# One-hot rows, routing offsets and the order of late products in a graph network with routed experts

**Profiler page.** How to read it: one execution, slowest core, us unless ns; L and a number is a source line. 1 busy time by engine, 2 the same in 40 slices (tenths; PEclk the granted TensorE clock), 3 DMA queues, 4 the chain that set the end, 5 groups by cost and what they waited for, 6 DMA issues and landing times.

```text
span 248.9 us, 6275 instructions
## 1 busy us (share of the span) xinstructions
PE 237.7 (95%) x1729; PEld 223.0 (90%) x1730; DVE 197.0 (79%) x756; ACT 189.9 (76%) x454; POOL 152.1 (61%) x258
## 2 busy tenths in 40 slices
PE   6989999999999999999999999999999999999990
PEld 5878888888989999999887899999999999999990
DVE  2999999999662899999845164888888888888796
ACT  4589999998456247766877779988888888999560
POOL 5546555556000189778781065887777777777955
PEclk9999999999999999999998999999999999999998
DMA  5997000000000000000000043111111111111112
GB/s 134 351 350 311 1 0 3 0 0 1 3 0 4 0 0 3 0 1 4 0 0 3 0 141 159 45 42 42 42 42 42 42 42 42 42 42 45 42 43 84
DMA packets 10338, 13.37 MB, mean 54 GB/s; under 512 B 936, under 2 KB 9808, under 8 KB 9936
## 3 DMA queue, kind: packets, MB, share of 16 engines
q1 hardware_dynamic: 10320, 13.15, 15.6%
HBM read 8.93 MB, written 4.21 MB: 53 GB/s over the span
## 4 chain that ended last, share of the span: by engine, by line
PE 83%; DVE 8%; POOL 2%; ACT 2%; issue 1%; DMA 1%; POOLq 0%; SPq 0%; DVEq 0%; ACTq 0%
PE psum L1312 81%; PE psum L1478 2%; DMA edges_col_i<-in_edges_col 1%; DVE stats L1167 1%; DVE stats L318 1%; DVE psum L1155 1%; DVE part_sum L1155 1%; POOL rstd L563 1%; ACT hT L750 1%; DVE x_sb L1187 0%; DVE u L858 0%; POOL rstd L294 0%; DVE psum L1179 0%; ACT b_bc L580 0%; DVE w_sel L873 0%
## 5 line engine op out<-in xcount | busy, mean ns | idle before, releaser
L750 ACT ACTIVATE hT<-psum,b_sel 128x256 f32<-128x256 f32 x128 | 50.3, 479 | 14.9 <-PE psum L1312 13.6
L1312 PE MATMUL psum<-w_sb,hT 128*128 x480 | 58.5, 275 | 0.3 <-ACT hT L750 0.3
L1312 PEld LDWEIGHTS psum<-w_sb,hT 128*128 128x128 f32 x480 | 56.1, 192 | 0.6 <-issue 0.5
L1312 PE MATMUL psum<-z_hi,w_sel 128*128 128x256 f32 x256 | 54.8, 298 | 0.0
L294 POOL TENSOR_TENSOR rstd<-var_eps,minus_half 128x4 f32<-128x4 f32 x46 | 48.1, 1046 | 3.6
L1312 PEld LDWEIGHTS psum<-z_hi,w_sel 128*128 128x128 f32 x256 | 43.1, 197 | 0.2
L728 ACT CAST w_sel<-w_parts 128x512 fp32r x64 | 36.7, 640 | 1.1 <-DVE route L1111 1.1
L1312 PE MATMUL psum<-z_lo,w_sel 128*128 128x256 f32 x128 | 36.8, 287 | 0.0
L309 POOL TENSOR_TENSOR minus_mean<-mean_var,minus_one 128x4 f32<-128x4 f32 x29 | 5.8, 200 | 49.6 <-DVE mean_var L324 48.8
L1312 PE MATMUL psum<-spread,b_bc 128*128 128x256 f32 x128 | 30.4, 380 | 0.2 <-issue 0.2
L448 POOL TENSOR_TENSOR z_lo<-edge_sb,z_hi 128x512 fp32r<-128x512 f32 x16 | 20.6, 1289 | 16.2 <-ACT z_hi L680 16.2
(11 more groups left out here) (196 smaller groups left out, 490.2 us busy)
## 6 DMA issues: line engine op xcount, KB each, us to landing
x_sb<-in_x SPq DMA_DIRECT2D x7, 512.0 KB, 8.5
out_y<-x_sb SPq DMA_DIRECT2D x14, 256.0 KB, 2.1
b_bc<-b_hbm SPq DMA_DIRECT2D x1, 1792.0 KB, 6.5
hT<-in_w SPq DMA_DIRECT2D x1, 1024.0 KB, 7.1
w_sb<-in_w SPq DMA_DIRECT2D x1, 1024.0 KB, 9.8
x_sb<-in_x SPq DMA_DIRECT2D x2, 256.0 KB, 3.8
out_y<-x_sb SPq DMA_DIRECT2D x4, 128.0 KB, 1.7
adj_sb<-in_adj SPq DMA_DIRECT2D x1, 256.0 KB, 4.6
```

The lines of the kernel that those rows point to most:

```text
L750: last = nc.scalar.activation(cut(hT, ((s * G + g) * TOP + k) * FC + c, N), banks[2 * g + k][:, c * N:(c + 1) * N], ACT.Gelu, bias=b1_sel[ ...
L1312: return nc.tensor.matmul(out_, lhsT, rhs, start=start, stop=stop)
```

**Starting point.**

| | us |
|---|---|
| median of 3 runs (250.09 to 250.41) | 250.24 |
| profiled execution's own time | 250.84 |
| its span | 248.9 |
| TensorE matmul busy | 237.7 (95%) |
| VectorE busy | 197.0 (79%) |
| ScalarE busy | 189.9 (76%) |
| GpSimd busy | 152.1 (61%) |

**Reference program.**

```python
h = layernorm(x)
Xq, Xv = h @ W_lin.T, h @ W_val.T                      # split into 4 heads
e = einsum('behd,hd->beh', leaky_relu(Xq[:, src] + Xq[:, dst], 0.2), a)
e = e + log(adj[src, dst] + 1e-8)
attn = softmax of e over the edges of each src         # segment max, exp, segment sum
x = x + segment_sum(attn * Xv[:, dst], src) @ W_out.T
u = layernorm(x)
p = softmax(mean(u, axis=1) @ Wr + br)                 # per batch, 8 experts
scale = min(1, capacity / expected_loads)              # loads: p summed over the batches
top_w, top_i = top_k(softmax(p * scale), 2); top_w = softmax(top_w)
y_e = gelu(u @ W1[e] + b1[e]) @ W2[e] + b2[e]          # for the two chosen experts
out = x + layernorm(sum of top_w * y_e + u) * gamma + beta
```

**Patch.**

- Head: the rounded copies of edges_col_f and ones and the two products "placed" go from VectorE to GpSimd; VectorE norms two of the four tiles instead of one in pairs 1 and 2; on TensorE the products of placed stand ahead of the second turn, in place of one filler product.
- Before the softmax: the first graph of the last pair is projected ahead of the adjacency products, and the value rows of pair 7 go behind the logit products.
- Before the routing: VectorE instead of GpSimd scales pair 14.
- Routing: the offsets are turned by a 32 x 32 transpose on VectorE instead of a TensorE product and lie in two partitions, one for each rank, which are read separately; the expected loads are summed from unnormalised exponentials with the reciprocals as weights; the first hidden products wait for the w1 copy of rank 0 alone; the tanh for the weights goes behind the w1 copies; the last copy of turned u goes to VectorE; fillers on TensorE are moved.

The diff, its core (declarations, constants and renumbered waits left out, eight columns of indentation taken off):

```diff
@@ -248,2 +251,6 @@
+def first_act(n):
+
+    return 2 * Z_DVE if isinstance(n, int) and 1 <= n < 3 else Z_DVE
+
 def late_bank(n):
@@ -281,4 +288,9 @@
+    ranked = [load_rank(engine, k, first, graphs) for k in range(TOP)]
+    return [ranked[k][g] for g in range(graphs) for k in range(TOP)]
+
+def load_rank(engine, k, first, graphs):
+
     _, values = nc.values_load_multi_w_load_instructions(
-        offsets_i[0:1, bass.ds(first * TOP, graphs * TOP)], engines=[engine], min_val=0, max_val=(X - 1) * EW,
+        offsets_i[k:k + 1, bass.ds(first, graphs)], engines=[engine], min_val=0, max_val=(X - 1) * EW,
         skip_runtime_bounds_check_because="the offsets are clamped to the table where they are computed")
@@ -286,2 +298,6 @@
+def load_offset(engine, b, k):
+
+    return load_rank(engine, k, b, 1)[0]
+
 W_LIN, W_VAL, W_OUT = (nets_sb[:, n * D:(n + 1) * D] for n in range(3))
@@ -423,4 +440,14 @@
                                 ALU.is_equal).then_inc(hot_ready, 1)
+    def place_rows(k):
+
+        nc.gpsimd.tensor_scalar(cut(placed, k, E), count_row[:], rank[:, k:k + 1], edges_col_f[:, k:k + 1],
+                                ALU.is_equal, ALU.mult).then_inc(placed_ready, 1)
     for i in range(6):
         turn(i, i % 2)
+        if i == 1:
+            nc.gpsimd.tensor_copy(edges_col_r[:], edges_col_f[:]).then_inc(placed_ready, 1)
+            nc.gpsimd.tensor_copy(ones_r[:], ones[:]).then_inc(placed_ready, 1)
+            pool.wait_ge(prep_steps, PREP_RANKED)
+        if 1 <= i <= K:
+            place_rows(i - 1)
@@ -486,6 +513,6 @@
             late_shift(NP - 3)
-    for n in range(NP - 2, NP):
-        late_shift(n)
+            late_shift(NP - 2)
+    late_shift(NP - 1)

-    for n in range(NP - 2, NP):
+    for n in range(NP - 1, NP):
         pool.wait_ge(shift2_ready, n + 1)
@@ -578,3 +605,3 @@
         act.wait_ge(shift1_ready, n + 1)
-        for t in range(Z_DVE, T):
+        for t in range(first_act(n), T):
             last = nc.scalar.activation(cut(z, s * T + t, D), cut(x_sb, n, T * D, t * D, D),
@@ -719,5 +746,2 @@
         copy_late(n)
-    act.wait_ge(routing_steps, RT_BELOW)
-    nc.scalar.activation(route[:, 9 * X:10 * X], route[:, 8 * X:9 * X], ACT.Tanh,
-                         scale=0.5).then_inc(routing_exps, 1)
@@ -733,5 +757,10 @@
     act.wait_ge(routing_steps, RT_OFFSETS)
-    for g in range(G):
-        choose_w1(0, g, load_offsets(ACTIVATION, g, 1))
-    copy_late(NP - 1)
+    for k in range(TOP):
+        chosen = w1_parts[:].rearrange("p (h e) -> p h e", h=2)[:, :, bass.ds(load_offset(ACTIVATION, 0, k), EW)]
+        nc.scalar.copy(cut(w1_sel, k, 2 * EW).rearrange("p (h e) -> p h e", h=2),
+                       chosen).then_inc((w1_first, w1_chosen)[k], 1)
+    choose_w1(0, 1, load_offsets(ACTIVATION, 1, 1))
+    act.wait_ge(routing_steps, RT_BELOW)
+    nc.scalar.activation(route[:, 9 * X:10 * X], route[:, 8 * X:9 * X], ACT.Tanh,
+                         scale=0.5).then_inc(routing_exps, 1)
     act.wait_ge(routing_steps, RT_B1)
@@ -740,5 +769,3 @@
         more = 2 if not isinstance(n, int) else min(NP - 1 - n, 2)
-        if isinstance(n, int) and n == 0:
-            first = load_offsets(ACTIVATION, G, 1)
-        if more:
+        if more and not (isinstance(n, int) and n == 0):
@@ -757,3 +784,4 @@
                 nc.scalar.activation(small[:, 9:10], small[:, 8:9], ACT.Tanh).then_inc(routing_exps, 1)
-                choose_w1(1, 0, first)
+                choose_w1(1, 0, load_offsets(ACTIVATION, G, 1))
+                offsets = load_offsets(ACTIVATION, G + 1, 2)
             elif g == 0 and more:
@@ -767,2 +795,3 @@
         turn(n, n)
+    act.wait_ge(uT_last, 1)
     with act.Fori(1, NP // 2 - 1) as j:
@@ -816,3 +845,3 @@
         dve.wait_ge(scale_ready, n + 1)
-        normed(cut(z, s, T * D), cut(x_sb, n, T * D), s, range(Z_DVE), z_dve_ready)
+        normed(cut(z, s, T * D), cut(x_sb, n, T * D), s, range(first_act(n)), z_dve_ready)
@@ -894,9 +923,2 @@
     low_half(1, 1)
-    chain(nc.vector.tensor_copy(edges_col_r[:], edges_col_f[:]), prep_steps, prep, False)
-    chain(nc.vector.tensor_copy(ones_r[:], ones[:]), prep_steps, prep, False)
-    for k in range(K):
-        chain(nc.vector.tensor_scalar(cut(placed, k, E), count_row[:], rank[:, k:k + 1],
-                                      edges_col_f[:, k:k + 1], ALU.is_equal, ALU.mult),
-              prep_steps, prep, False)
-    assert prep[0] == PREP_PLACED
     statistics(cut(x_sb, 3, T * D), 1)
@@ -1049,3 +1071,4 @@
         x1_means(n)
-    scaled(NP - 3, slot(NP - 3), T)
+    for n in range(NP - 3, NP - 1):
+        scaled(n, slot(n), T)
     dve.wait_ge(usum_ready, 1)
@@ -1079,2 +1102,14 @@
     chain(nc.vector.max_index(top_i[:], col(11), col(7)), routing_steps, rt)
+    chain(nc.vector.tensor_copy(chosen[:, 0:8], top_i[:]), routing_steps, rt)
+    chain(nc.vector.transpose(chosen_rows[:], chosen[:]), routing_steps, rt)
+    chain(nc.vector.tensor_scalar(offsets_i[:], chosen_rows[0:TOP, :], float(EW), float((X - 1) * EW),
+                                  ALU.mult, ALU.min), routing_steps, rt, False)
+    assert rt[0] == RT_OFFSETS
+    for k in range(TOP):
+        chain(nc.vector.tensor_scalar(col(13 + k), count_row[0:B, 0:X], chosen[:, k:k + 1], None,
+                                      ALU.is_equal), routing_steps, rt, False)
+    assert rt[0] == RT_HOTS
+    chain(nc.vector.tensor_scalar(col(8), col(11), route[:, 11 * X:11 * X + 1], None, ALU.subtract),
+          routing_steps, rt, False)
+    assert rt[0] == RT_BELOW
@@ -1087,20 +1122,10 @@
-    chain(spread_by_graph(TOP, top_i[:, 0:TOP]), routing_steps, rt, False)
-    assert rt[0] == RT_SPREAD
-    chain(nc.vector.tensor_scalar(col(8), col(11), route[:, 11 * X:11 * X + 1], None, ALU.subtract),
-          routing_steps, rt, False)
-    assert rt[0] == RT_BELOW
-    chain(nc.vector.tensor_copy(col(12), top_i[:]), routing_steps, rt)
-    for k in range(TOP):
-        chain(nc.vector.tensor_scalar(col(13 + k), count_row[0:B, 0:X],
-                                      route[:, 12 * X + k:12 * X + k + 1], None,
-                                      ALU.is_equal), routing_steps, rt, False)
-    assert rt[0] == RT_HOTS
     dve.wait_ge(routing_products, 3)
-    chain(nc.vector.tensor_scalar(offsets_i[:], banks[7][:, 0:B * TOP], float(EW), float((X - 1) * EW),
-                                  ALU.mult, ALU.min), routing_steps, rt, False)
-    assert rt[0] == RT_OFFSETS
-    dve.wait_ge(routing_products, 4)
     chain(nc.vector.tensor_copy(expertT[:, 0:TOP * B], banks[6][0:X, 0:TOP * B]), routing_steps, rt, False)
     assert rt[0] == RT_TURNED
+    dve.wait_ge(routing_products, 4)
+    chain(nc.vector.tensor_copy(b1_sel[:], banks[5][:, 0:FC * TOP * B]), routing_steps, rt, False)
+    assert rt[0] == RT_B1
+    dve.wait_ge(u_turned, NP)
+    nc.vector.tensor_copy(cut(uT_sb, NP - 1, G * N), banks[late_bank(NP - 1)]).then_inc(uT_last, 1)
@@ -1119,5 +1144,2 @@
     assert rt[0] == RT_DIFF
-    dve.wait_ge(routing_products, 5)
-    chain(nc.vector.tensor_copy(b1_sel[:], banks[5][:, 0:FC * TOP * B]), routing_steps, rt, False)
-    assert rt[0] == RT_B1
     dve.wait_ge(routing_exps, 3)
@@ -1381,6 +1403,3 @@
     turn(2, 0)
-    stay_warm(1, banks[4])
-    pe.wait_ge(nets_in, 32)
-    turn(3, 1)
-    pe.wait_ge(prep_steps, PREP_PLACED)
+    pe.wait_ge(placed_ready, 2 + K)
     for k in range(K):
@@ -1392,2 +1411,4 @@
     last.then_inc(sorted_ready, 1)
+    pe.wait_ge(nets_in, 32)
+    turn(3, 1)
     for i in range(4, NP):
@@ -1419,2 +1440,3 @@
     gather_graph(NP - 1, 1)
+    linear_graph(NP - 1, 0).then_inc(q_ready, 1)
     pe.wait_ge(adj_picked, 2)
@@ -1425,4 +1447,3 @@
     last.then_inc(adj_turned, 1)
-    for g in range(G):
-        linear_graph(NP - 1, g).then_inc(q_ready, 1)
+    linear_graph(NP - 1, 1).then_inc(q_ready, 1)
@@ -1440,4 +1461,2 @@
     pe.wait_ge(log_adj_ready, 1)
-    for g in range(G):
-        value_rows(V_EARLY - 1, g, 7)
     pe.wait_ge(weighed_ready, NP + 1)
@@ -1450,2 +1469,4 @@
     last.then_inc(softmax_turned, 1)
+    for g in range(G):
+        value_rows(V_EARLY - 1, g, 7)
     pe.wait_ge(params_in, PARAMS)
@@ -1471,6 +1492,6 @@
             pe.wait_ge(u_dve_ready, n + 1)
-        if n == NP - 3:
-            pe.wait_ge(u_dve_ready, NP - 5)
-        if n > NP - 3:
-            pe.wait_ge(u_pool_ready, n - (NP - 3))
+        if NP - 3 <= n < NP - 1:
+            pe.wait_ge(u_dve_ready, n - 2)
+        if n == NP - 1:
+            pe.wait_ge(u_pool_ready, 1)
         bank = late_bank(n)
@@ -1535,2 +1556,3 @@
     sum_rows(NP - 1).then_inc(usum_ready, 1)
+    stay_warm(1, banks[0])
     pe.wait_ge(uT_ready, NP - LAST)
@@ -1538,11 +1560,8 @@
     mm(banks[6][0:B, 0:X], usum[:], router_centred[:]).then_inc(routing_products, 1)
-    turned(NP - 4)
-    turned(NP - 3)
-    stay_warm(1, banks[0])
-    pe.wait_ge(routing_steps, RT_PROBS)
```

(51 more changed lines are left out.)

**Outcome.** New time over old: 1.0045, so close to no change.

The kernel after takes 250.94 us (median of 20 runs, 250.66 to 251.84); the kernel before, run beside it, 250.2 us (20 runs, 249.17 to 252.0). The ratio is 1.0045, 95% interval 1.0029 to 1.006: slower by 0.45%, where 248.2 us had been forecast. The runs of the kernel before spread over 2.8 us here, and its profiled execution held a stretch at half clock; on one chip where both were run again (the sixth experiment) the kernel after was 1.85 us slower.

A forecast was written before the change was run, and what follows sets the result against it. TensorE was taken to bound the kernel nearly everywhere, so only its idle and slow stretches could be won back: 250.2 - 0.45 (head) - 0.5 (softmax) - 1.0 (routing) = 248.2 us, range 247.0 to 249.6.

The forecast's parts named there:

- The head: Before the second turn: one-hot products move into TensorE's wait for z_lo and off VectorE; 0.45 us gained.
- the strongest way to a slower kernel: Offsets read in two calls each turn, a third of 0.90 us exposed in some 14 turns: about 252.4 us; slower 0.12.
- The second tile on VectorE: In the head: VectorE, nearly as full as TensorE there, takes two extra tiles; set against the gain, no separate size.
- The softmax: Scan at 68.20 us starts some 0.8 us earlier; only TensorE's 0.53 us wait for attn goes; 0.5 us gained.
- The routing: Offsets to first hidden products: offsets 0.6 us earlier, wait for one w1 copy instead of two; 1.0 us gained.
- The stretch at half clock: TensorE at granted clock 0.50 over 135 to 138 us, expected to remain about as long.

The follow-up runs named there:

- the sixth experiment: Kernel after, unchanged, run again beside the kernel before on one chip: 251.13 us against 249.28 us, ratio 1.0067.

**Why the prediction was wrong.**

The main cause of the slower kernel is that each read of the chosen experts' offsets into registers became two register loads. Taking the second load out of the kernel after, with the transpose made twice as wide for it and all else left, brought it from 250.94 us (251.13 on another chip) to 249.37 us, level with the 249.25 us of the kernel before on that chip (the ratio to the kernel before fell from 1.0045 and 1.0067 to 1.0006). Putting a second load into the kernel before, with nothing else, took it from 249.28 to 251.0 us. The head, with the one-hot rows moved to GpSimd, is a second loss: put back without touching the loads, it left the kernel at 250.21 us, still slower; with one load it is worth 1.11 us.

The loads. The prediction named them as the strongest way to a slower kernel, sized at 4 us if exposed in each of 14 turns, and left them out of its sum. That was the first step that failed. They are exposed, but not in every turn: from one graph's output products to the next TensorE takes about 3.2 us, and a longer step comes once in a pass of the expert loop, which is two turns, at its beginning. In the middle of a pass two loads cost nothing, nor in the unrolled turn behind the loop. From the traces of the kernel after with two loads and with one: 2.51 - 1.87 = 0.64 us from the offsets to the first hidden product, 4.96 - 4.77 = 0.19 us ahead of the first pass, and 86.21 - 85.68 = 0.53 us over the expert stage (149.11 to 235.32 us against 147.98 to 233.66), 1.36 us in all. The last results of these two traces lie 1.66 us apart; 0.33 us of that was there before the offsets were written, 0.20 us of it already in the head, where the two kernels are the same, so it is not the loads'. In the kernel before with two loads the entry to the loop and the stage grew by 0.25 and 1.41 us, close to the 1.72 us measured.

The 0.64 us fits a load that shows at its whole length where TensorE has no matmuls left to run, and the profile does put 0.59 us of waiting there down to TensorE's own issue. The Trainium skill, "DMA: Bandwidth & Descriptors", section "Latency and other measured facts", gives a tensor_load a floor of about 600 ns. This trace agrees at the first hidden product; at the start of a pass only 0.17 to 0.35 us of a load showed, and no run tells how much of it the queued matmuls cover. In the kernel before with two loads, where fillers and the wait for ScalarE's copy of w1 lay over the load, the first hidden product came no later (135.06 against 135.07 us).

The head. The prediction counted 0.45 us gained, from one-hot products moved into a gap of TensorE and rows moved off VectorE. That was the second step that failed, with the wrong sign. It did not ask what stands on GpSimd at that moment: the layer-norm chain for which TensorE's gap was waiting. With the rows there, the second turn started at 16.14 us instead of 15.50; with the rows, their copies and the order of their products put back it started at 15.32 us. Between the two kernels with one load, the head as changed comes 0.39 us later at the router's product and costs 1.11 us of the time. The second tile on VectorE, which the prediction feared, cost nothing: with it the turn started 0.22 us earlier than without.

The reciprocal root of pair 1, a power on GpSimd, ended at 13.03 us instead of 12.41 with the rows on VectorE. Of these 0.62 us the row in front makes up 0.16; the rest is the power itself, which now met VectorE's subtraction too late: it took 1.02 us when it began 0.07 us before the subtraction and 1.48 us when it began 0.12 us after. The kernel before shows the same once, 1.56 us, for a power that began 0.02 us after it. Another 0.20 us of the second turn's delay came further on, where a product on VectorE took 0.49 us beside the second row on GpSimd and 0.29 us without it. The Trainium skill, "SBUF — State Buffer", section "Who interferes with whom", calls the port pair that VectorE and GpSimd share an exclusive lock. The traces agree in one order: a power that began second was longer, and the subtraction kept its 0.69 us. In the other order they show no lock: where the power began first, both kept their times (1.02 and 0.69 us) although they overlapped. That the lock is the reason was not tried by itself.

The softmax. 0.5 us were counted for a wait of TensorE that goes. With the head as before and one load the first attention product came at 74.58 us instead of 74.87: 0.29 us. The wait of 0.53 us did go, but the scan came only 0.44 us earlier, not 0.8, a new wait of 0.18 us for VectorE stood ahead of the products of log_adj, and the head of that execution ran 0.05 us later: 0.53 - 0.18 - 0.05 = 0.30 us. The mechanism was right; the term was too large by the new wait.

The routing. 1.0 us were counted, and that was right without the second load: from the router's product to the first hidden product the kernel before took 6.35 us, the kernel with one load and the old head 5.34 us. In the kernel after it was 5.95 us. The stretch at half clock was expected to remain, since idle moments stay around the routing; in the profile of the kernel after it was absent. It gives no gain of the change, since the kernel before with two loads, the same up to there, idle moments included, ran through that stretch at full clock in its own profile and was 1.40 us earlier behind it.

What is left of the change, without the second load and with the old head, measured 248.26 us against 249.25 us: 0.99 us faster, where softmax and routing had been counted as 1.5 us. At the first hidden product it is 1.25 us ahead (133.82 against 135.07 us), at the first output product 0.99 (137.51 against 138.50 us at full clock); the 0.26 us between are TensorE's wait for the first gelu of ScalarE, 0.57 us instead of 0.31. Together, 0.99 us won, about 1.1 us lost in the head and 1.4 us (by the traces) to 1.95 us (by the times on one chip, with the old head) lost in the loads make a kernel 1.5 to 2.1 us slower; 1.85 us were measured where both were run on one chip.

**What to carry to other kernels.**

A register load takes its place in the engine's own list: the same values in two loads instead of one made a kernel 1.72 us slower. Count loads, not values, above all at the start of a loop's pass and where the engine has nothing queued, and lay the values out so that one load brings all that a turn needs. Before work is moved to an engine that looks idle, look whether its idle moment is the one in which the bottleneck waits for its next result: one-hot rows of 1.2 to 1.3 us each on a GpSimd that was busy for 61% of the time delayed TensorE by 0.6 us. A profile of one execution may hold a stretch at half clock; compare such a stretch with another execution before it is put down to the change.

**What was not expected of the hardware.**

In the kernels with two loads from two partitions the short steps of the expert loop took about 3.205 us, with one load, or with two loads from one partition, 3.225 us. No run explains it.

The last store's landing was waited for 1.9 to 2.0 us in the three profiles with the rows on GpSimd and 1.4 to 1.5 us in the five without. It makes up about half of the 1.11 us that the head cost; between the last results of the two kernels with one load only 0.31 us lie (their last steps on VectorE start at 244.01 and 243.70 us). Why a change at 10 us should reach the last store is open.

The same instructions ran at a granted clock of 0.50 over 135 to 138 us in one execution of the kernel before and at 1.00 in one of the kernel that differs from it only in loads. In both, TensorE had idled for 0.46 us up to 131.6 us and was busy without a break from 133 to 135 us, so that alone does not decide it; what does is open.
